# Layer 2 of a four-layer graph network on one core: transposes of the last tile's exponentials open a step, scores lie between them, four attends end it, with one step less of lag

## The chip, the cores and the metric

The kernel runs on one core of one Trainium2 chip. The time is the device time of one execution in microseconds (us). The kernel before takes 568.79 us (median of three runs, 568.32 to 570.25). The profile comes from one more execution, which took 568.13 us; the span from its first to its last instruction is 566.3 us, so 1.8 us lie around the span.

## The reference, cut to what matters

Four layers follow one another on a graph of 2048 nodes with 256 features; after each, the input is added and every row is normalised (`_layernorm`). The change is in the third and the fourth, called layer 2 and layer 3 here, which the kernel runs together, tile by tile.

```python
def _L2(x, adj):                       # the third layer
    q = x @ Wq.T + bq;  k = x @ Wk.T + bk;  v = x @ Wv.T + bv
    a = q @ k.T / sqrt(256) + adj + adj
    return softmax(a, axis=-1) @ v

def _L3(x, adj):                       # the fourth layer, 8 heads
    s = einsum('hqk,hmk->hqm', q, k) * kd ** -0.5
    s = s + 0.01 * eye - 1e16 * (1.0 - max(adj, eye))
    return einsum('hqm,hmk,hko->qo', softmax(s), v, Wo)

x = _layernorm(x + _L0(x, adj));  x = _layernorm(x + _L1(x, adj))
x = _layernorm(x + _L2(x, adj));  x = _layernorm(x + _L3(x, adj))
```

In layer 3 the mask of 1e16 leaves each node only itself wherever `adj` is below 1. The kernel proves that on the fly (`needs_general_path`) and then computes the layer as one product of a tile with a folded matrix, `wvo_sb`; the general path stands behind a branch that this input does not take.

## The kernel before

The 2048 rows are 16 tiles of 128. Layers 0 and 1 run first, until about 303 us; the change leaves them as they are. From there on a loop of steps (`over_tiles`) runs layers 2 and 3 together. Each engine runs its own list of instructions in order, written out by hand, and the lists meet only at semaphores: `wait_ge` holds an engine until another has counted so far. The first steps and the last stand unrolled, the steps between run in a hardware loop of two steps, for even and odd tiles (`s` is 0 or 1).

A float32 operand that must stay exact is split into a high and a low part, so a product takes three passes of TensorE (hi by hi, hi by lo, lo by hi). For one tile of layer 2 the work is:

- **queries** (L1215 to L1217), once for a pair of tiles, in two halves of 6 matmuls; ScalarE (L597) and VectorE (L838) split the result.
- **scores** (L1225 to L1227), four chunks of 512 columns with 6 matmuls each, each chunk in a PSUM bank of its own. VectorE adds the mask in place and takes the maximum (`mask_scores`, L832), then makes the row's shift (L959, L962). ScalarE takes the exponential of the whole tile in one instruction (L644).
- **transpose_weights** (L1313): the exponentials are transposed by TensorE, four blocks to a chunk, into two PSUM banks by turns; chunk 2 may only start when chunk 0 has been read. ScalarE writes the high part (`weights_hi`, L634), VectorE the low part (`weights_lo`, L906).
- **attend** (L1328 to L1330): 12 matmuls a chunk against the values.
- VectorE divides by the row sum and adds the input (L924, L926), takes mean and variance (L740, L744); GpSimd makes the reciprocal root (L430, L432); VectorE normalises (`norm`, L751, tile `xn`). With that, layer 2 is done.
- **transpose_rows** (L1342) and a ScalarE copy (L657) turn the rows over, **mix** (L1354) is layer 3's product, and VectorE and GpSimd add, normalise (L914, L916, L919, L466, L469, L946) and store.

Step t of TensorE in the kernel before: all four score chunks of tile t-1; then chunks 0 and 1 of the transposes of tile t-2; the rows of tile t-3; half of the queries; attend 0 of tile t-2; transposes 2; attend 1; the other half of the queries; transposes 3; attends 2 and 3; the mix of tile t-3. The exponential that ScalarE takes during step t belongs to tile t-1, the one whose scores opened the step; its transposes come a step later. In VectorE's step the four masks and the shift stand ahead of `weights_lo` of chunks 0 and 1.

Of the kernel before, what the change touches and what calls it, by code (L numbers as in the profile page):

```python
# [90 lines left out]
def tile_cols(t):  # L91
    return bass.ds(t * P, P)
# [7 lines left out]
def build(nc, x, xT, adj, adjT, adj_diag, w0, wqT, bq, wkT, bk, wvT, bv, hwk, hwq, hwv, hwvT, hwo, hwo_rows,  # L100
          ident_in, out):
    with ExitStack() as ctx:
# [129 lines left out]
        mixed_last = wide[:, 0, 0:D]  # L232

        def mixed_of(u):
            return mixed_last if isinstance(u, int) and u >= TILES - 3 else mixed

# [76 lines left out]
        def score_order(u):  # L313


            return (0, 2, 1, 3) if isinstance(u, int) and u == 0 else range(CHUNKS)

# [83 lines left out]
        def _(pool):  # L401
# [60 lines left out]
            def step2(t, s):  # L462
                if active(t, 1):
# [7 lines left out]
                if active(t, 0):  # L471
                    norm_scale(L2, t, s)
                    keep_rows(L2, t, s)

                if active(t, 1):
                    u = t - 1
                    pool.wait_ge(L2["xT"], u + 1)
                    nc.gpsimd.tensor_copy(XT[:, :, tile_cols(u)], xT_tile[:, 1 - s, :, :]).then_inc(L2["xT_all"], 1)
# [13 lines left out]
        def _(act):  # L492
# [143 lines left out]
            def step2(t, s):  # L636
                if active(t, 2):
                    weights_hi(t - 2, 0)
                    weights_hi(t - 2, 1)
                if active(t, 1):  # L640
                    u = t - 1
                    act.wait_ge(L2["nmax"], u + 1)
                    wait(act, L2["rsum"], u - 1)
                    nc.scalar.activation(raw[:, 1 - s, :], raw[:, 1 - s, :], ACT.Exp, bias=nmax[:, 1 - s, :],  # L644
                                         accum_out=wsum[:, 1 - s, :]).then_inc(L2["exp"], 1)
                pair = s == 0 and active(t, 0) and not (isinstance(t, int) and t < 2)
                if pair:
                    queries_hi(t, 0, q_out)
                if active(t, 2):
                    weights_hi(t - 2, 2)  # L650
                if active(t, 3):
                    u = t - 3
# [3 lines left out]
                    act.wait_ge(L2["q_lo"], t + 1 if active(t, 0) else TILES)  # L656
                    nc.scalar.activation(xT_tile[:, 1 - s, :, :], xT_out2, ACT.Copy).then_inc(L2["xT"], 1)  # L657
                if pair:
                    queries_hi(t, 1, q_out)
                if active(t, 2):  # L660
                    weights_hi(t - 2, 3)

            over_tiles(act, step2, lag=3, peel=4)
# [26 lines left out]
        def _(dve):  # L690
# [217 lines left out]

            def step2(t, s):
                if isinstance(t, int) and t == 2:  # L910
                    needs_general_path()
                def layer3_sum(u):
                    dve.wait_ge(L2["mixed"], u + 1)
                    nc.vector.tensor_tensor(y3[:, :], mixed_of(u), xn[:, s, :], ALU.add).then_inc(L2["y3"], 1)  # L914
                    dve.wait_ge(L2["y3"], u + 1)
                    nc.vector.bn_stats(stats3[:, :], y3[:, :]).then_inc(L2["stats3"], 1)  # L916
                    dve.wait_ge(L2["stats3"], u + 1)
                    own_instruction(dve, dve_held)
                    nc.vector.bn_aggr(mv3[:, :], stats3[:, :]).then_inc(L2["mv3"], 1)  # L919

                def layer2_sum(u, b):
                    dve.wait_ge(L2["attended"], (u + 1) * CHUNKS)
                    dve.wait_ge(L2["exp"], u + 1)
                    nc.vector.reciprocal(rsum[:, :], wsum[:, b, :]).then_inc(L2["rsum"], 1)  # L924
                    dve.wait_ge(L2["rsum"], u + 1)
                    nc.vector.scalar_tensor_tensor(ysum[:, b, :], attended, rsum[:, :], X2[:, u, :],  # L926
                                                   ALU.mult, ALU.add).then_inc(L2["y"], 1)


                last_weights = isinstance(t, int) and t == TILES + 1  # L930
                if active(t, 4) and not last_weights:
                    layer3_sum(t - 4)
                if active(t, 3):
                    layer2_sum(t - 3, 1 - s)
                if last_weights:
                    weights_lo(t - 2, 0)
                    weights_lo(t - 2, 1)
                if active(t, 3):
                    statistics(L2, t - 3, 1 - s)
                if last_weights:  # L940
                    layer3_sum(t - 4)
                if active(t, 4):
                    u = t - 4
                    dve.wait_ge(L2["rstd3"], u + 1)
                    wait(dve, L2[f"stored{s}"], (u - s) * 8)
                    nc.vector.tensor_scalar(out_tile[:, s, :], y3[:, :], mv3[:, 0:1], rstd3[:, :],  # L946
                                            ALU.subtract, ALU.mult).then_inc(L2["out"], 1)
                if active(t, 1):
# [3 lines left out]
                    for n, q in enumerate(score_order(u)):  # L952
                        if not (isinstance(t, int) and t == 1 and n < 3):
                            mask_scores(u, b, n, q)
# [537 lines left out]
```

## Time and profile before

| what | value |
|---|---|
| time, median of 3 runs | 568.79 us |
| the profiled execution | 568.13 us, span 566.3 us |
| TensorE busy | 519.4 us (92%) |
| VectorE, ScalarE, GpSimd busy | 368.6, 206.2, 112.2 us (65%, 36%, 20%) |
| chain of waits, by engine | TensorE 72%, VectorE 16%, issue 6% |
| layers 2 and 3, from 302.9 us to the end | 263.4 us, of which TensorE is busy 240.6 |

"Busy" is the share of time in which an engine has an instruction in work. Since matmuls are pipelined, the starts of neighbouring matmuls tell their cost better than their own lengths: an attend's matmul is 280 ns long but starts 120 ns after the one before. The chain of waits goes back from the last instruction to what released it, again and again, so an engine with a large share there sets the time. TensorE does so here, and VectorE where TensorE waits for it.

### The profile page before, as it was taken

How to read it: one execution, taken by the hardware profiler on the slowest of the kernel's cores; microseconds unless marked ns; L12 is line 12 of the kernel's file. 1: busy time of each engine (PE TensorE's matmuls, PEld its weight loads, DVE VectorE, ACT ScalarE, POOL GpSimd, SP SyncE). 2: the span in 40 equal slices, each digit the busy share in tenths (PEclk: the TensorE clock that was granted, in tenths of full speed). 3: DMA queues.
4: the chain of work that ended last, by engine and by line, in shares of the span. 5: the costliest groups of instructions: out<-in, count | busy, mean ns of one | idle time of the engine just before them, and what ended most of it. 6: DMA issues, size and time to landing. Idle time of an engine off the chain costs nothing.

```text
span 566.3 us, 9898 instructions
## 1 busy us (share of the span) xinstructions
PE 519.4 (92%) x3254; PEld 458.5 (81%) x3254; DVE 368.6 (65%) x742; ACT 206.2 (36%) x335; POOL 112.2 (20%) x250
## 2 busy tenths in 40 slices
PE   1989999999998999999978999999999999999983
PEld 0569998999887888888866888888888888888782
DVE  3789866777798788788635555555555545565543
ACT  3478552444515334434213223333322233332220
POOL 0332431211213223213310010111111110111112
PEclk9999999999999999999979999999999999999996
DMA  8969863544344323423400221211122222201200
GB/s 350 388 253 390 346 230 138 187 183 150 146 149 150 139 89 142 148 89 133 150 0 1 75 85 75 84 54 44 78 83 83 83 74 83 75 22 79 84 10 21
DMA packets 13271, 72.86 MB, mean 129 GB/s; under 512 B 1856, under 2 KB 4160, under 8 KB 5184
## 3 DMA queue, kind: packets, MB, share of 16 engines
q1 hardware_dynamic: 12240, 68.04, 32.5%
q10 hardware_dynamic: 1008, 4.52, 2.0%
q8 instruction: 13, 0.21, 0.2%
q14 instruction: 10, 0.08, 0.0%
HBM read 70.46 MB, written 2.10 MB: 128 GB/s over the span
## 4 chain that ended last, share of the span: by engine, by line
PE 72%; DVE 16%; issue 6%; POOL 2%; ACT 1%; DMA 1%; DVEq 1%; ACTq 0%; POOLq 0%
PE psum L1155 11%; PE psum L1328 6%; PE psum L1225 5%; PE psum L1227 5%; PE psum L1226 5%; PE psum L1330 5%; PE psum L1329 5%; PE psum L1139 3%; PE psum L1138 3%; PE psum L1137 3%; DVE part_lo L906 3%; DVE XT_low L761 3%; PE psum L1354 3%; PE psum L1313 2%; PE psum L1092 2%
## 5 line engine op out<-in xcount | busy, mean ns | idle before, releaser
L1155 PE MATMUL psum<-X,incidences 128*128 128x256 f32 x512 | 118.0, 380 | 1.8 <-DVE incidences L766 1.8
L1155 PEld LDWEIGHTS psum<-X,incidences 128*128 128x128 f32 x512 | 93.9, 190 | 13.6 <-issue 2.7
L634 ACT ACTIVATE part_hi<-psum 128x512 fp32r<-128x512 f32 x64 | 36.5, 596 | 156.0 <-PE psum L1313 155.7
L1328 PE MATMUL psum<-opA_hi,part_hi 128*128 128x256 f32 x256 | 77.9, 304 | 13.1 <-DVE part_lo L906 12.8
L1330 PE MATMUL psum<-opA_hi,part_lo 128*128 128x256 f32 x256 | 72.2, 282 | 0.0
L1329 PE MATMUL psum<-opA_lo,part_hi 128*128 128x256 f32 x256 | 72.2, 282 | 0.0
L906 DVE TENSOR_TENSOR part_lo<-psum,part_hi 128x512 fp32r<-128x512 f32 x64 | 42.6, 687 | 34.3 <-ACT part_hi L634 34.2
L1328 PEld LDWEIGHTS psum<-opA_hi,part_hi 128*128 128x128 f32 x256 | 48.6, 190 | 19.2 <-issue 15.7
L1137 PE MATMUL psum<-opA_hi,part_hi 128*128 128x256 f32 x192 | 54.6, 284 | 0.0
L1138 PE MATMUL psum<-opA_lo,part_hi 128*128 128x256 f32 x192 | 54.3, 283 | 0.0
L1139 PE MATMUL psum<-opA_hi,part_lo 128*128 128x256 f32 x192 | 54.3, 283 | 0.0
L1225 PE MATMUL psum<-keyT_hi,q_hi 128*128 128x512 f32 x128 | 54.1, 423 | 0.0
L832 DVE CUSTOM_DVE_ANT_0 raw<-psum,raw 128x512 f32<-128x512 f32 x64 | 43.1, 689 | 12.5 <-PE psum L1227 11.5
L1227 PE MATMUL psum<-keyT_hi,q_lo 128*128 128x512 f32 x128 | 51.2, 400 | 0.0
L1226 PE MATMUL psum<-keyT_lo,q_hi 128*128 128x512 f32 x128 | 51.2, 400 | 0.0
L1329 PEld LDWEIGHTS psum<-opA_lo,part_hi 128*128 128x128 f32 x256 | 48.8, 191 | 0.1
L1330 PEld LDWEIGHTS psum<-opA_hi,part_lo 128*128 128x128 f32 x256 | 48.7, 190 | 0.0
L430 POOL TENSOR_TENSOR veps<-mv,ln_eps 128x1 f32<-128x1 f32 x48 | 13.6, 282 | 163.1 <-DVE mv L744 163.1
L550 ACT ACTIVATE part_hi<-raw 128x512 fp32r<-128x512 f32 x48 | 30.0, 630 | 42.1 <-PE psum L1139 42.1
L735 DVE TENSOR_TENSOR part_lo<-raw,part_hi 128x512 fp32r<-128x512 f32 x48 | 32.3, 688 | 13.3 <-ACT part_hi L550 12.1
L766 DVE TENSOR_TENSOR incidences<-raw,XT_low 128x1024 f32<-128x1024 f32 x32 | 39.2, 1225 | 1.1
L761 DVE SCALAR_TENSOR_TENSOR XT_low<-raw,psum 128x1024 f32<-128x1024 f32 x32 | 38.8, 1212 | 0.0
(182 smaller groups left out, 1036.7 us busy)
## 6 DMA issues: line engine op xcount, KB each, us to landing
raw<-adjT_dram SPq DMA_DIRECT2D x30, 1024.0 KB, 4.8
raw<-adj_dram SPq DMA_DIRECT2D x22, 1024.0 KB, 4.8
X<-adj_dram SPq DMA_DIRECT2D x6, 1024.0 KB, 5.7
X<-adjT_dram SPq DMA_DIRECT2D x2, 1024.0 KB, 15.7
XT<-xT_dram ACTq DMA_DIRECT2D x1, 2048.0 KB, 19.3
X<-x_dram SPq DMA_DIRECT2D x2, 1024.0 KB, 6.6
out_dram<-out_tile SPq DMA_DIRECT2D x16, 128.0 KB, 1.7
stage<-hwvT_dram ACTq DMA_DIRECT2D x1, 512.0 KB, 6.4
```

Source lines behind the costliest of these rows:

```text
L761: nc.vector.scalar_tensor_tensor(heads[:, cols].rearrange("p (j i) -> p j i", i=P), part.rearrange("p (j i) -> p j i", i=P), 0.0, rc_out[s ...
L906: nc.vector.tensor_tensor(part_lo[:, q, :], bank[q % 2][:, :], f32(part_hi[:, q, :]), ALU.subtract).then_inc(L2["w_lo"], 1)
L1137: nc.tensor.matmul(acc_weighted[s], hi, opA_hi[:, j, :], start=j == 0, stop=False)
L1138: nc.tensor.matmul(acc_weighted[s], hi, opA_lo[:, j, :], start=False, stop=False)
L1139: last = nc.tensor.matmul(acc_weighted[s], lo, opA_hi[:, j, :], start=False, stop=False)
L1155: last = nc.tensor.matmul(acc_weighted[s], inc[s][:, j * P:(j + 1) * P], X[:, j, :], start=j == 0, stop=j == TILES - 1)
L1225: nc.tensor.matmul(wide[:, q, :], q_hi[:, c, cols], keyT_hi[:, c, keys], start=c == 0, stop=False)
L1226: nc.tensor.matmul(wide[:, q, :], q_hi[:, c, cols], keyT_lo[:, c, keys], start=False, stop=False)
L1227: last = nc.tensor.matmul(wide[:, q, :], q_lo[:, c, cols], keyT_hi[:, c, keys], start=False, stop=c == DC - 1)
L1328: nc.tensor.matmul(attended, hi, opA_hi[:, j, :], start=j == 0, stop=False)
L1329: nc.tensor.matmul(attended, hi, opA_lo[:, j, :], start=False, stop=False)
L1330: last = nc.tensor.matmul(attended, lo, opA_hi[:, j, :], start=False, stop=j == TILES - 1)
```

## The change

It puts the four engines' lists of layers 2 and 3 in another order. No arithmetic is added and none is left out.

- TensorE's step t now opens with transposes 0 and 1 of tile t-1; then come score chunks 0 and 1 of tile t, transposes 2, score chunk 2, the rows of tile t-2, transposes 3, score chunk 3, the first half of the next pair's queries (odd steps), the mix of tile t-2, and four attends of tile t-1 in a row, with the second half of the queries between the second and the third.
- The exponential of tile t is now needed when step t+1 begins; the four attends of step t lie between.
- VectorE's step starts with the sum and the statistics of tile t-2, then interleaves `weights_lo`, `norm`, layer 3's sum and the masks as TensorE's new order brings them. ScalarE and GpSimd follow.
- The lag from a tile's scores to its store is one step shorter, and the special place for the last tiles' mix (`mixed_last`) goes. Two more steps at the end are unrolled (`tail=2`).

```diff
 # GpSimd (in step2)
+                if active(t, 0):
+                    norm_scale(L2, t, s)
+                    keep_rows(L2, t, s)
                 if active(t, 1):
                     u = t - 1
                     pool.wait_ge(L2["mv3"], u + 1)
...
 # ScalarE
+                if active(t, 1):
+                    for q in range(CHUNKS - 1):
+                        weights_hi(t - 1, q)
                 if active(t, 2):
+                    u = t - 2
...
+                    nc.scalar.activation(xT_tile[:, s, :, :], xT_out2, ACT.Copy).then_inc(L2["xT"], 1)
+                if active(t, 1):
+                    weights_hi(t - 1, CHUNKS - 1)
+                if pair is not None:
+                    queries_hi(pair, 0, q_out)
+                if active(t, 0):
+                    act.wait_ge(L2["nmax"], t + 1)
...
+                if pair is not None:
+                    queries_hi(pair, 1, q_out)
 # VectorE
+                if active(t, 2):
+                    layer2_sum(t - 2, s)
+                    statistics(L2, t - 2, s)
+                if active(t, 1):
+                    weights_lo(t - 1, 0)
+                if active(t, 2):
+                    norm(L2, t - 2, s)
                 if active(t, 3):
+                    layer3_sum(t - 3, 1 - s)
+                if active(t, 1):
+                    weights_lo(t - 1, 1)
+                if active(t, 0):
+                    dve.wait_ge(L2[f"in{s}"], loaded(t, s))
+                    wait(dve, L2["mx"], t)
+                    mask_scores(t, s, 0, 0)
+                    mask_scores(t, s, 1, 1)
...
+                    layer3_norm(t - 3, 1 - s)
                 if active(t, 1):
+                    weights_lo(t - 1, 2)
+                if active(t, 0):
+                    mask_scores(t, s, 2, 2)
+                if active(t, 1):
+                    weights_lo(t - 1, 3)
+                if active(t, 0):
+                    mask_scores(t, s, 3, 3)
+                    row_shift(t, s)
+                if pair is not None:
+                    for o in range(DC):
+                        queries_lo(pair, o, q_out)
 # TensorE
+                if weighed:
+                    transpose_weights(t - 1, 1 - s, 0)
+                    transpose_weights(t - 1, 1 - s, 1)
+                if scored and s == 0:
+                    pe.wait_ge(L2["q_lo"], t + DC)
+                if scored and not first:
+                    score_chunk(t, s, 0)
+                    score_chunk(t, s, 1)
+                if weighed:
+                    transpose_weights(t - 1, 1 - s, 2)
+                if scored:
+                    score_chunk(t, s, 2)
                 if active(t, 2):
+                    all_read = t + 2 - s if scored else TILES
+                    transpose_rows(t - 2, s, min(all_read, TILES) if isinstance(t, int) else all_read)
+                if weighed:
+                    transpose_weights(t - 1, 1 - s, 3)
+                if scored:
+                    score_chunk(t, s, 3)
+                if pair is not None:
+                    wait(pe, L2["xT"], t - 1)
+                    queries(pair, 0, q_out)
+                if active(t, 2):
+                    mix(t - 2, s)
+                if weighed:
...
+                    attend(t - 1, 0)
+                    attend(t - 1, 1)
+                if pair is not None:
+                    queries(pair, 1, q_out)
+                if weighed:
+                    attend(t - 1, 2)
+                    attend(t - 1, 3)
```

Three places show how instructions stand in a row now. The first is TensorE in an odd step, just ahead of the loop. Before: the end of the scores, the transposes of chunks 0 and 1 (`ident,raw`), the rows (`ident,xn`), and at once attend 0.

```order
L1227 MATMUL psum<-keyT_hi,q_lo 128x512
L1313 MATMUL psum<-ident,raw 128x128 x8
L1342 MATMUL psum<-ident,xn 128x128 x2
L1328 MATMUL psum<-opA_hi,part_hi 128x256
L1329 MATMUL psum<-opA_lo,part_hi 128x256
L1330 MATMUL psum<-opA_hi,part_lo 128x256
L1328 MATMUL psum<-opA_hi,part_hi 128x256
L1329 MATMUL psum<-opA_lo,part_hi 128x256
```
Now, in the same step: transposes 2, score chunk 2 (`keyT`, `q`), the rows, transposes 3, and the start of score chunk 3.

```order
L1291 MATMUL psum<-ident,raw 128x128 x4
L1220 MATMUL psum<-keyT_hi,q_hi 128x512
L1221 MATMUL psum<-keyT_lo,q_hi 128x512
L1222 MATMUL psum<-keyT_hi,q_lo 128x512
L1220 MATMUL psum<-keyT_hi,q_hi 128x512
L1221 MATMUL psum<-keyT_lo,q_hi 128x512
L1222 MATMUL psum<-keyT_hi,q_lo 128x512
L1314 MATMUL psum<-ident,xn 128x128 x2
L1291 MATMUL psum<-ident,raw 128x128 x4
L1220 MATMUL psum<-keyT_hi,q_hi 128x512
```
What read the transposes at once before (an attend) has moved to the step's end, and scores stand after each group of transposes.

The second place is VectorE, at the beginning of a step near the end of the tiles. Before: layer 3's sum (`vf`), layer 2's sum (`ysum`) and statistics, layer 3's output, then the masks (`raw,mx`).

```order
L914 TENSOR_TENSOR vf<-psum,xn 128x256
L916 BN_STATS stats<-vf 128x6
L919 BN_AGGR mv<-stats 128x2
L924 RECIPROCAL rsum<-wsum 128x1
L926 SCALAR_TENSOR_TENSOR ysum<-psum,rsum,X 128x256
L740 BN_STATS stats<-ysum 128x6
L744 BN_AGGR mv<-stats 128x2
L946 TENSOR_SCALAR out_tile<-vf,mv,rstd 128x256
L832 ISA raw,mx<-psum,raw 128x512
L832 ISA mx 128x1
L832 ISA raw,mx<-psum,raw 128x512
L832 ISA mx 128x1
```
Now: layer 2's sum and statistics, `part_lo` of chunk 0, the normalised rows `xn`, layer 3's sum, `part_lo` of chunk 1, then the first masks.

```order
L905 RECIPROCAL rsum<-wsum 128x1
L907 SCALAR_TENSOR_TENSOR ysum<-psum,rsum,X 128x256
L733 BN_STATS stats<-ysum 128x6
L737 BN_AGGR mv<-stats 128x2
L899 TENSOR_TENSOR part_lo<-psum,part_hi 128x512
L744 TENSOR_SCALAR xn<-ysum,mv,rstd 128x256
L913 TENSOR_TENSOR vf<-psum,xn 128x256
L915 BN_STATS stats<-vf 128x6
L918 BN_AGGR mv<-stats 128x2
L899 TENSOR_TENSOR part_lo<-psum,part_hi 128x512
L825 ISA raw,mx<-psum,raw 128x512
L825 ISA mx 128x1
```
Two of the four `part_lo` have moved ahead of all masks, and `xn` and layer 3's sum stand between those two.

The third is TensorE in the last step that transposes exponentials (tile 15), with the semaphores waited for. Before:

```order
L1313 MATMUL psum<-ident,raw 128x128 [waits l2_w_lo,l2_exp]
L1313 MATMUL psum<-ident,raw 128x128 x3
L1313 MATMUL psum<-ident,raw 128x128 [waits l2_w_lo]
L1313 MATMUL psum<-ident,raw 128x128 x3
L1328 MATMUL psum<-opA_hi,part_hi 128x256 [waits l2_w_lo,l2_y3,l2_y]
L1329 MATMUL psum<-opA_lo,part_hi 128x256
```
Now:

```order
L1291 MATMUL psum<-ident,raw 128x128 [waits l2_w_lo,l2_exp]
L1291 MATMUL psum<-ident,raw 128x128 x3
L1291 MATMUL psum<-ident,raw 128x128 [waits l2_w_lo]
L1291 MATMUL psum<-ident,raw 128x128 x3
L1291 MATMUL psum<-ident,raw 128x128 [waits l2_w_lo]
L1291 MATMUL psum<-ident,raw 128x128 x3
L1314 MATMUL psum<-ident,xn 128x128 [waits l2_q_lo,l2_xT,l2_xn]
L1314 MATMUL psum<-ident,xn 128x128
L1291 MATMUL psum<-ident,raw 128x128 [waits l2_w_lo]
L1291 MATMUL psum<-ident,raw 128x128 x3
L1323 MATMUL psum<-wvo_sb,xT_tile 128x256 [waits l2_y,l2_y3,l2_xT]
```
There are no scores left in this step, so all four groups of transposes stand one behind the other, and the attends follow only after the mix.

## Rows read from the trace of the kernel before

**Rows 1.** The page's groups: line, names, count | busy, mean ns | idle before, releaser.

```profile
L1328 PE MATMUL psum<-opA_hi,part_hi 128*128 128x256 f32 x256 | 77.9, 304 | 13.1 <-DVE part_lo L906 12.8
...
L634 ACT ACTIVATE part_hi<-psum 128x512 fp32r<-128x512 f32 x64 | 36.5, 596 | 156.0 <-PE psum L1313 155.7
...
L906 DVE TENSOR_TENSOR part_lo<-psum,part_hi 128x512 fp32r<-128x512 f32 x64 | 42.6, 687 | 34.3 <-ACT part_hi L634 34.2
...
L832 DVE CUSTOM_DVE_ANT_0 raw<-psum,raw 128x512 f32<-128x512 f32 x64 | 43.1, 689 | 12.5 <-PE psum L1227 11.5
```
**Rows 2.** Timeline of TensorE, two steps: start, length (us), line, count [idle before].

```profile
404.19 1.03 PE L1313 MATMUL psum<-ident,raw 128*128 128x128 f32 x8
...
405.20 0.36 PE L1215 MATMUL psum<-keyT_hi,m_hi 128*128 x1
...
406.54 0.36 PE L1328 MATMUL psum<-opA_hi,part_hi 128*128 128x256 f32 x1 [0.38 <-DVE part_lo L906]
...
408.05 0.60 PE L1313 MATMUL psum<-ident,raw 128*128 128x128 f32 x4
...
408.40 0.36 PE L1328 MATMUL psum<-opA_hi,part_hi 128*128 128x256 f32 x1
...
408.60 0.28 PE L1329 MATMUL psum<-opA_lo,part_hi 128*128 128x256 f32 x1
...
409.92 0.28 PE L1215 MATMUL psum<-keyT_hi,m_hi 128*128 x1
...
410.64 0.60 PE L1313 MATMUL psum<-ident,raw 128*128 128x128 f32 x4
...
412.73 0.39 PE L1328 MATMUL psum<-opA_hi,part_hi 128*128 128x256 f32 x1
...
414.26 1.02 PE L1354 MATMUL psum<-wvo_sb,xT_tile 128*128 128x256 f32 x4
...
414.94 0.58 PE L1225 MATMUL psum<-keyT_hi,q_hi 128*128 128x512 f32 x1
...
415.36 0.39 PE L1226 MATMUL psum<-keyT_lo,q_hi 128*128 128x512 f32 x1
...
420.72 1.03 PE L1313 MATMUL psum<-ident,raw 128*128 128x128 f32 x8
...
423.07 0.36 PE L1328 MATMUL psum<-opA_hi,part_hi 128*128 128x256 f32 x1 [1.09 <-DVE part_lo L906]
...
436.45 1.03 PE L1313 MATMUL psum<-ident,raw 128*128 128x128 f32 x8
```
**Rows 3.** Timelines of TensorE and VectorE around the end of an attend.

```profile
318.37 0.28 PE L1330 MATMUL psum<-opA_hi,part_lo 128*128 128x256 f32 x1
...
318.48 0.39 PE L1225 MATMUL psum<-keyT_hi,q_hi 128*128 128x512 f32 x1
...
319.98 0.18 DVE L744 BATCH_NORM_AGGREGATE mv<-stats 128x2 f32<-128x6 f32 x1
```
**Rows 4.** Timelines of TensorE and ScalarE, last scores of tile 0, its exponential.

```profile
302.45 0.39 PE L1227 MATMUL psum<-keyT_hi,q_lo 128*128 128x512 f32 x1
302.89 0.50 PE L1225 MATMUL psum<-keyT_hi,q_hi 128*128 128x512 f32 x1
...
304.20 2.01 ACT L644 ACTIVATE raw<-raw,nmax 128x2048 f32<-128x2048 f32 x1 [2.17 <-DVE nmax L962]
...
306.11 0.18 ACT L644 ACTIVATION_READ_ACCUMULATOR raw<-raw,nmax 128x1 f32 x1
```
**Rows 5.** Timelines of TensorE and VectorE, last attend of the kernel, last `xn`.

```profile
554.11 0.28 PE L1330 MATMUL psum<-opA_hi,part_lo 128*128 128x256 f32 x1
...
556.98 0.41 DVE L751 TENSOR_SCALAR xn<-ysum,mv,rstd 128x256 f32<-128x256 f32 x1 [0.71 <-POOL rstd L432]
```
**Rows 6.** Busy time by stretch: sum, PE, PEld, DVE, ACT, POOL, PEclk, DMA, GB/s.

```profile
287.80:291.20 3.40, 0.00 (x0) 0.00 (x0) 2.53 (x10) 0.84 (x2) 1.64 (x3) 0.84 0.00 0
291.20:296.60 5.40, 5.38 (x16) 4.55 (x17) 1.12 (x3) 0.54 (x2) 0.40 (x1) 0.50 0.00 0
```

More of the change, by code:

```diff
@@ L636, in step2 @@
             def step2(t, s):
+                pair = next_pair(t, s)
+                if active(t, 1):
+                    for q in range(CHUNKS - 1):
+                        weights_hi(t - 1, q)
                 if active(t, 2):
[L638 to L652, printed above, removed]
+                    u = t - 2
                     act.wait_ge(L2["xT_ps"], u + 1)
@@ L1288, in _, with transpose_weights @@
             pe.wait_ge(L1["value_lo"], TILES)
-            def step2(t, s):
-                if isinstance(t, int) and t == 2:
+            def transpose_weights(v, b, q):
+                if q == 0:
+                    pe.wait_ge(L2["exp"], v + 1)
+                wait(pe, L2["w_lo"], v * CHUNKS + q - 1)
+                for k in range(SUB):
+                    j = q * SUB + k
+                    last = nc.tensor.transpose(bank[q % 2][:, k * P:(k + 1) * P],
+                                               raw[:, b, j * P:(j + 1) * P], ident[:, :])
+                last.then_inc(L2["tr_ps"], 1)
@@ new lines, in attend @@
+            def attend(v, q):
+                if q == 0:
+                    wait(pe, L2["y"], v)
+                    wait(pe, L2["y3"], v - 1)
+                pe.wait_ge(L2["w_lo"], v * CHUNKS + q + 1)
+                for k in range(SUB):
+                    j = q * SUB + k
+                    hi, lo = (part[:, q, k * P:(k + 1) * P] for part in (part_hi, part_lo))
+                    nc.tensor.matmul(attended, hi, opA_hi[:, j, :], start=j == 0, stop=False)
+                    nc.tensor.matmul(attended, hi, opA_lo[:, j, :], start=False, stop=False)
+                    last = nc.tensor.matmul(attended, lo, opA_hi[:, j, :], start=False, stop=j == TILES - 1)
+                last.then_inc(L2["attended"], 1)
@@ new lines, in transpose_rows, with mix @@
+            def transpose_rows(u, b, queries_read):
+                pe.wait_ge(L2["xn"], u + 1)
+                wait(pe, L2["xT"], u)
+                pe.wait_ge(L2["q_lo"], queries_read)
+                for c in range(DC):
+                    last = nc.tensor.transpose(xT_out2[:, c, :], xn[:, b, c * P:(c + 1) * P], ident[:, :])
+                last.then_inc(L2["xT_ps"], 1)
+            def mix(u, b):
+                pe.wait_ge(L2["xT"], u + 1)
+                wait(pe, L2["y3"], u)
+                pe.wait_ge(L2["y"], u + 1)
+                for c in range(DC):
+                    last = nc.tensor.matmul(mixed, xT_tile[:, b, c, :], wvo_sb[:, c, :],
+                                            start=c == 0, stop=c == DC - 1)
+                last.then_inc(L2["mixed"], 1)
@@ L1384, in step2 @@
-                if active(t, 3) and not last_steps:
-                    mix(t - 3)
-            over_tiles(pe, step2, lag=3, peel=4)
+                    score_chunk(t, s, 0)
[6 more added lines that the diff above has]
+                if scored and not first:
+                    score_chunk(t, s, 0)
+                    score_chunk(t, s, 1)
```

210 lines of the change are left out of this document (55 added, 155 removed).

## The prediction

> **What bounds the kernel now.** I read the page's busy shares and the chain of waits first: TensorE is busy 92% of the span and holds 72% of the chain, so TensorE's own row of matmuls sets the time, and a change can win only what TensorE waits for. The page's groups come next. Among TensorE's groups in layers 2 and 3 nearly all idle time stands in one: the first matmul of an attend, 13.1 us, 12.8 of it until VectorE's `part_lo` [rows 1]. That view counts a pause only where nothing is in the pipe, so the timeline of two steps has to tell the rest.
>
> There I count from start to start [rows 2]. Two steps last from 404.19 to 436.45, 32.26 us. The eight transposes and the rows take 1.01 (404.19 to 405.20). Then come six query matmuls, worth 0.80, so attend 0 could begin at 406.00; it begins at 406.54. In the odd step the eight transposes and the rows end at 421.73 and attend 0 begins at 423.07. Attend 3 comes at 412.73, where transposes 3 (0.35 from 410.64) and attend 2 (1.52) allow 412.51. So 0.54, 1.34 and 0.22 us are lost at three places, and the like of the last again in the odd step. The reason is the same each time: transposes stand right ahead of what uses them, and ScalarE's 596 ns and VectorE's 687 ns [rows 1] have to pass in between. In the even step the queries cover a part of it.
>
> **The change, part by part.** It removes no instruction from TensorE's loop and adds none. It moves work so that scores lie between transposes and between an exponential and its use. I price a step anew from the same rows [rows 2], as if nothing had to be waited for:
>
> - transposes 0 and 1 with the rows 1.01; transposes 2 and 3, each 0.35 (408.05 to 408.40), 0.70;
> - 24 score matmuls: 23 of them from 415.36 to 420.72, so 0.233 each, 5.59;
> - mix 0.68 (414.26 to 414.94);
> - four attends: eleven matmuls from 408.60 to 409.92, so 0.12 each, 48 make 5.76;
> - restarts: the first matmul after float32 work costs extra. After transposes it is 0.08 (408.40 to 408.60 against 0.12), after the mix 0.19 (414.94 to 415.36 against 0.233). The new step has three of the first kind and one of the second, 0.43.
>
> Sum 14.17 us; with a pair's two query halves (0.72 each, 409.92 to 410.64) 15.61. Two steps 29.78 against 32.26: 2.48 us less.
>
> Transposes followed by scores do not occur in the trace. The bounds are 0 and the 0.19 after the mix; I take the 0.08 after transposes, since what goes before is the same instruction. Three a step over 14 steps make -3.4 and +4.6 us for the ends.
>
> Whether nothing has to be waited for is a matter of VectorE's new order. Let a step begin at 0. By the price list transposes 2 are due at 3.75 (0.87, two score chunks of 1.40, a restart), the rows at 5.58, transposes 3 at 5.72, the next step at 14.17 or 15.61. An attend's last matmul ends 0.17 after the next instruction starts, and mean and variance are there at 1.68 (318.48 to 320.16) [rows 3]. `part_lo` 0 follows, done at 2.37; transposes 2 need it at 3.75. The normalised rows are done 3.00 after the attend's end (554.39 to 557.39) [rows 5], at 3.17, and are due at 5.58. Layer 3's sum comes next, three instructions of the kind that took 1.5 together with the division [rows 3], so 4.67 at the latest; `part_lo` 1 ends at 5.36. Transposes 3 are due at 5.72: the margin is 0.36, the thinnest of all. From there VectorE has two masks of 0.69 [rows 1], layer 3's output 0.41 (like the row in [rows 5]), `part_lo` 2, mask 2, `part_lo` 3, mask 3, done at 9.9. From the end of the last score to the exponential 1.36 passed with one mask in it (302.84 to 304.20), and the exponential took 2.09 to 306.29 [rows 4]; so it ends at about 12.7. The next step needs it at 14.17, 1.5 us later; in an odd step ScalarE's first query part comes before the exponential, but the queries give 1.44 more. So I cost VectorE's, ScalarE's and GpSimd's moves at nothing: TensorE's scores and attends hide them.
>
> SP's list is as before. A tile's `raw` is loaded once its buffer's last transposes are done, now some 6 us into a step, and its first mask comes over one step later, so the loads keep their cover. GpSimd now makes layer 2's root before layer 3's; what stands behind it there, layer 3's root, is needed only after the second mask.
>
> **The two ends.** Step 1 begins at 302.89 [rows 4]. Two score chunks end at 305.8, the exponential of tile 0 at 306.29, and transposes 0 and 1 run to 307.2. Here no scores lie ahead of transposes 2, which wait for `part_lo` 0: 0.35 of transposes, ScalarE 0.60, VectorE 0.69 and the handing over (0.4 as an estimate from [rows 4], 302.84 to 304.20) give 308.4. Then 0.35, scores, 0.35, scores, queries and attends follow, to 319.2. Steps 2 to 15 make 14 x 14.17 + 6 x 1.44 = 207.0, so step 16 begins at 526.2. It has no scores to hide anything: transposes 2 start at 2.4, the rows at 3.2, transposes 3 when `part_lo` 1 is there, at 5.4. Then 0.35, mix 0.68, 0.19 and attends 5.76: 12.4 us. The last attend ends at 538.75. In the trace it ended at 554.39 [rows 5], and 11.9 us followed up to the span's end; nothing in the new order makes that end longer, as layer 3's sum of tile 14 is done while tile 15 is turned over. So the span ends at 550.65, 15.65 us earlier, and the time is 568.13 - 15.65 = **552.5 us**. The profiled execution lies 0.66 under the median, less than the doubt in any term.
>
> **The rivals.**
>
> *TensorE's clock falls in step 16.* In the trace TensorE did nothing from 287.8 to 291.2, and the next 5.4 us of dense matmuls ran at a granted clock of 0.50, the lower level of 1.2 GHz [rows 6]. In step 16 it has 1.7 us of work in the first 5.4. Against it: no pause there is longer than 2.2. The price is half of such a dense stretch, 2.7 us: 555.2. The Trainium skill (TensorE: Matmul & The Clock Gate, "Why this matters for your kernels") speaks against leaving the array idle between bursts, because the clock goes back to half; by that rule it would be 555.2, and the row agrees for a pause of 3.4 us. For pauses broken by transposes these rows say nothing.
>
> *Transposes 3 wait in each step.* The margin of 0.36 goes if GpSimd's answer or VectorE's in-order list is 1 us later than laid out; `xn` and layer 3's sum stand ahead of `part_lo` 1. Then 0.64 in 14 steps, 9 us: 561.5. Against it stands that the 3.00 of [rows 5] contain GpSimd's answer.
>
> *The waits only move.* The order is new, but each step loses its 1.1 or so at transposes 2 and 3 instead of at the attends: 568. This is also the case in which the change does not do what it says. It needs `part_lo` 0 and 1 both over 1 us late, against two margins.
>
> *The exponential comes too late, and the kernel is slower.* One step less of lag means that the scores, masks, shift and exponential of a tile have to fit into the step that transposes the tile before. If the chain on VectorE ends x later than laid out, an even step waits x - 1.5 and an odd one x - 2.9. Two steps have 2.24 to lose (15.65 over seven), so it decides from x = 3.3 on; at 4 the loss is 3.6 in each of seven pairs, 25 us: 578. For it speaks that VectorE has ten instructions in a row between the step's start and the shift, each behind a handover; against it, that a third more time than the rows give would be needed.
>
> **How the numbers follow.** My forecast 0.52, with a range of its own of 549 to 557 (the two ends of the restarts); the clock 0.18; transposes 3 waiting 0.18; the waits moved 0.05; the late exponential 0.07. A range of 549 to 562 leaves out the last two and a little at either end, 0.2. A difference under 0.3% (1.7 us) can't be told from none in this kernel. The first three cases are faster, 0.88, with 0.01 of the fourth 0.89; same 0.04; slower 0.07.
>
> **What would show it.** In the new profile two steps last 29.8 us, from one exponential to the one after the next; the idle time ahead of attends by `part_lo` is gone; transposes start 0.06 after scores end; the exponential ends over 1 us before its transposes. The first matmul of a score chunk after transposes shows the restart. Step 16 shows pauses of about 1.5 and 2 us, and the windows there the clock. I am wrong if transposes show waits for `part_lo` or for the exponential in every pair, or if steps last as long as before.

## The result and the profile after

The changed kernel takes 553.4 us (median of 4 runs, 551.0 to 556.3) against 569.5 us (median of 4, 568.3 to 570.7) for the kernel before in the same runs: a ratio of 0.972, interval 0.966 to 0.978. The forecast was 552.5 us in a range of 549 to 562. The profiled execution is one of the quicker ones: 551.4 us, a span of 549.6 us against 566.3.

On the profile's page of the changed kernel these are busy times, the share of the chain of waits, TensorE's granted clock in 40 slices, and the group of an attend's first matmul (L1303; it was L1328 in [rows 1], where the 13.1 us of idle time stood):

```profile
PE 512.4 (93%) x3254; PEld 456.3 (83%) x3254; DVE 362.7 (66%) x742; ACT 210.1 (38%) x335; POOL 109.5 (20%) x250
PEclk9999999999999999999997999999999999999997
PE 78%; DVE 12%; issue 4%; POOL 2%; ACT 1%; DMA 1%; DVEq 0%; ACTq 0%; POOLq 0%
L1303 PE MATMUL psum<-opA_hi,part_hi 128*128 128x256 f32 x256 | 75.2, 294 | 0.0
```

No idle time is left ahead of the attends. What TensorE still waits for from 296 us on, with releaser, sum, times and longest:

```profile
PE psum L1291 <- DVE part_lo L899: 3.5, 3, 1.3
PE psum L1314 <- DVE xn L744: 2.9, 1, 2.9
PE psum L1274 <- DVE xT_lo L867: 1.3, 1, 1.3
PE psum L1323 <- ACT xT_tile L643: 0.5, 1, 0.5
PE psum L1291 <- ACT raw L651: 0.4, 1, 0.4
```

All of these lie ahead of layer 2, in step 1 or behind the last score: none lies between 319 and 526 us. The timeline of TensorE shows a pair of steps, each opened by eight transposes (L1291), and the start of a score chunk behind them:

```profile
378.88 1.03 PE L1291 MATMUL psum<-ident,raw 128*128 128x128 f32 x8
393.05 1.03 PE L1291 MATMUL psum<-ident,raw 128*128 128x128 f32 x8
393.84 0.48 PE L1220 MATMUL psum<-keyT_hi,q_hi 128*128 128x512 f32 x1
394.16 0.39 PE L1221 MATMUL psum<-keyT_lo,q_hi 128*128 128x512 f32 x1
398.77 0.60 PE L1291 MATMUL psum<-ident,raw 128*128 128x128 f32 x4
408.66 1.03 PE L1291 MATMUL psum<-ident,raw 128*128 128x128 f32 x8
```

14.17 and 15.61, together 29.78 us, where [rows 2] had 32.26. The first score matmul takes 0.32 to its successor, 0.09 over the usual 0.233. In the same step VectorE's `part_lo` 1 and ScalarE's exponential:

```profile
397.27 0.66 DVE L899 TENSOR_TENSOR part_lo<-psum,part_hi 128x512 fp32r<-128x512 f32 x1
402.47 2.01 ACT L651 ACTIVATE raw<-raw,nmax 128x2048 f32<-128x2048 f32 x1 [0.39 <-DVE nmax L932]
```

`part_lo` 1 ends at 397.93, 0.84 us ahead of transposes 3 (398.77); the exponential ends at 404.57 (with its accumulator's read), 4.1 us ahead of the next step.

The last tile's step has the two pauses that the prediction laid out:

```profile
526.35 1.03 PE L1291 MATMUL psum<-ident,raw 128*128 128x128 f32 x8
528.68 0.66 PE L1291 MATMUL psum<-ident,raw 128*128 128x128 f32 x4 [1.29 <-DVE part_lo L899]
531.15 0.66 PE L1291 MATMUL psum<-ident,raw 128*128 128x128 f32 x4 [1.26 <-DVE part_lo L899]
541.36 0.44 PE L1314 MATMUL psum<-ident,xn 128*128 128x128 f32 x2 [2.94 <-DVE xn L744]
```

One thing is not explained by this profile. The four times stand at two levels, 551.0 and 551.4 against 555.4 and 556.3, with a mean granted clock of 0.987 and 0.977.

### The profile page after: what moved, and what is told of

Same layout as the page of the kernel before. It is cut to its first block, busy times and chain, and to the rows that moved or that the text cites. A ratio compares the mean times of both kernels' runs of the same rounds, so it can differ in the third digit from the quotient of the medians.

```text
span 549.6 us, 9836 instructions
## 1 busy us (share of the span) xinstructions
PE 512.4 (93%) x3254; PEld 456.3 (83%) x3254; DVE 362.7 (66%) x742; ACT 210.1 (38%) x335; POOL 109.5 (20%) x250
## 4 chain that ended last, share of the span: by engine, by line
PE 78%; DVE 12%; issue 4%; POOL 2%; ACT 1%; DMA 1%; DVEq 0%; ACTq 0%; POOLq 0%
PE psum L1150 11%; PE psum L1305 6%; PE psum L1303 6%; PE psum L1304 6%; PE psum L1220 5%; PE psum L1221 5%; PE psum L1222 5%; PE psum L1291 5%; PE psum L1134 3%; PE psum L1133 3%; PE psum L1132 3%; DVE XT_low L754 3%; PE psum L1323 3%; PE psum L1087 2%; PE psum L1062 2%
## 5 line engine op out<-in xcount | busy, mean ns | idle before, releaser
L1303 PE MATMUL psum<-opA_hi,part_hi 128*128 128x256 f32 x256 | 75.2, 294 | 0.0
L429 POOL TENSOR_TENSOR veps<-mv,ln_eps 128x1 f32<-128x1 f32 x48 | 11.9, 248 | 300.0 <-DVE mv L737 300.0
L1220 PE MATMUL psum<-keyT_hi,q_hi 128*128 128x512 f32 x128 | 55.4, 433 | 0.0
L1132 PE MATMUL psum<-opA_hi,part_hi 128*128 128x256 f32 x192 | 54.6, 284 | 0.0
L1303 PEld LDWEIGHTS psum<-opA_hi,part_hi 128*128 128x128 f32 x256 | 49.1, 192 | 0.4
L905 DVE RECIPROCAL rsum<-wsum 128x1 f32<-128x1 f32 x16 | 2.6, 164 | 58.7 <-PE psum L1305 58.7
L651 ACT ACTIVATE raw<-raw,nmax 128x2048 f32<-128x2048 f32 x16 | 32.1, 2006 | 23.5 <-DVE nmax L932 23.4
```

The source lines that it names most:

```text
L1132: nc.tensor.matmul(acc_weighted[s], hi, opA_hi[:, j, :], start=j == 0, stop=False)
L1220: nc.tensor.matmul(wide[:, q, :], q_hi[:, c, cols], keyT_hi[:, c, keys], start=c == 0, stop=False)
L1303: nc.tensor.matmul(attended, hi, opA_hi[:, j, :], start=j == 0, stop=False)
```

## Experiments

**Is the gain the cover or the shorter lag?** The change does two things at once: it puts scores between the transposes and their users, and it shortens the lag by a step. The first experiment takes the kernel before and adds the cover alone, and that for transposes 0 and 1.

```diff
 # TensorE, kernel before, step t
+                        for q in range(CHUNKS):
+                            if q == CHUNKS - 1:
+                                transpose_weights(0)
+                                transpose_weights(1)
                             pe.wait_ge(L2["masked"], (u - 1) * CHUNKS + q + 1)
                             scores(u, 1 - s, q)
...
 # VectorE
+                        if n == CHUNKS - 1 and active(t, 2):
+                            weights_lo(t - 2, 0)
+                            weights_lo(t - 2, 1)
...
                             mask_scores(u, b, n, q)
...
-                if active(t, 2) and not last_weights:
-                    weights_lo(t - 2, 0)
-                    weights_lo(t - 2, 1)
```

> The kernel before, with its lag of two steps, but with transposes 0 and 1 between score chunks 2 and 3 of the same step, and the low halves 0 and 1 on VectorE ahead of mask 3. If the gain is the cover of attend 0's wait (0.54 and 1.34 us in a pair of steps before), a pair takes 32.26 - 1.88 + 2 restarts of 0.09 = about 30.55 us, and 7.5 pairs take some 12.8 us off: 556 to 558 us, with attend 3's wait of 0.22 still there in a pair. If the gain comes from the shorter lag (one step less at the end), the time stays at 566 to 570 us.

It gained nothing: 570.7 us, ratio 1.003 (0.9995 to 1.007). That is the time expected if the gain came from the shorter lag, but the trace gives another reason. ScalarE and TensorE in one step, first of the kernel before, where the instruction behind the last score starts at 388.47, then of this kernel, where it starts at 388.72:

```profile
390.10 2.01 ACT L644 ACTIVATE raw<-raw,nmax 128x2048 f32<-128x2048 f32 x1
392.32 0.60 PE L1313 MATMUL psum<-ident,raw 128*128 128x128 f32 x4
392.95 0.60 ACT L634 ACTIVATE part_hi<-psum 128x512 fp32r<-128x512 f32 x1 [0.76 <-PE psum L1313]
```

```profile
390.35 2.01 ACT L644 ACTIVATE raw<-raw,nmax 128x2048 f32<-128x2048 f32 x1 [2.17 <-DVE nmax L965]
390.37 0.60 PE L1304 MATMUL psum<-ident,raw 128*128 128x128 f32 x4
392.35 0.58 ACT L634 ACTIVATE part_hi<-psum 128x512 fp32r<-128x512 f32 x1
393.70 0.39 PE L1319 MATMUL psum<-opA_hi,part_hi 128*128 128x256 f32 x1 [0.87 <-DVE part_lo L906]
409.27 0.38 PE L1215 MATMUL psum<-keyT_hi,m_hi 128*128 x1 [0.86 <-ACT xT_tile L657]
```

The exponential begins 1.63 us later in both. What comes forward is transposes 2: in the kernel before they started 2.22 us after the exponential, here 0.02. The high half 2 (L634), whose transposes end at about 390.7, now stands behind the exponential until 392.35, and attend 2 waits 0.87. In the other step of the pair the copy `xT_tile` stands behind it and the queries wait 0.86. A pair takes 32.30 us: the waits only moved. So the cover alone is not enough.

The second experiment keeps the old lag and that cover, and moves one instruction: the exponential goes to the end of ScalarE's step.

```diff
 # ScalarE, kernel of the experiment above
-                    nc.scalar.activation(raw[:, 1 - s, :], raw[:, 1 - s, :], ACT.Exp, bias=nmax[:, 1 - s, :],
-                                         accum_out=wsum[:, 1 - s, :]).then_inc(L2["exp"], 1)
...
                 if active(t, 2):
                     weights_hi(t - 2, 3)
...
+                    nc.scalar.activation(raw[:, 1 - s, :], raw[:, 1 - s, :], ACT.Exp, bias=nmax[:, 1 - s, :],
+                                         accum_out=wsum[:, 1 - s, :]).then_inc(L2["exp"], 1)
```

> The kernel e3_cover_old_lag (old lag, transposes 0 and 1 between score chunks 2 and 3) with one edit more: the exponential stands last in ScalarE's step, behind the high half 3. In e3 a pair of steps took 32.30 us with two waits of 0.87 us (attend 2 on a low half, the queries on xT), both behind the exponential of 2.0 us on ScalarE. If the gain needs both the cover and an exponential that no operand of the step stands behind, the two waits go and a pair takes 32.30 - 1.74 = about 30.6 us: some 12 us off, lowest runs at 553 to 556 us. If the old lag itself bounds the pair, it stays at 32 us and the lowest runs at 565 to 567 us.

Here the gain is: 551.7 us at the least, median 555.7, ratio 0.977 (0.973 to 0.981), a span of 549.8 against the changed kernel's 549.6. The lowest run is 1.3 us under the expected 553 to 556, and the interval leaves open whether the gain is over 2%. A pair takes 30.31 us (transposes start at 382.19, 396.59, 412.50), and TensorE waits for nothing in the loop. So what pays is that no operand of a step stands behind either its own transposes or the exponential. The exponential's move without the cover was not run; in the kernel before, the high half 2 begins 0.76 us after ScalarE has become free (the third row above), so it didn't stand behind the exponential there. The lag itself is nearly free:

| kernel | pair of steps, us | transposes 0 of tile 15 | its rows, last on TensorE but the mix | span |
|---|---|---|---|---|
| before | 32.26 | 543.20 | 557.45 | 566.3 |
| cover, old lag | 32.30 | 542.01 | 556.25 | 564.5 |
| the same, exponential last | 30.31 | 527.88 | 542.10 | 549.8 |
| changed | 29.78 | 526.35 | 541.36 | 549.6 |

With the new lag a pair is 0.53 shorter, but the last tile's step is longer (15.01 against 14.22 from its first transposes to its rows), as no scores are left to cover it. The end behind those rows is 0.54 longer too, mostly as the last mix took 1.77 against 1.13. (Layer 2 begins within 0.7 us at the same time in these four, at 302.08 to 302.77.)

**How thin is the margin at transposes 3?**

```diff
 # VectorE, changed kernel
+                    if active(t, 3):
+                        for n in range(3):
+                            nc.vector.tensor_tensor(incidences[:, s, n * BLK:(n + 1) * BLK],
+                                                    X2[:, 0:2, :].rearrange("p t d -> p (t d)"),
+                                                    X2[:, 2:4, :].rearrange("p t d -> p (t d)"), ALU.add)
                     weights_lo(t - 1, 1)
```

> The changed kernel with three additions of 128x512 on VectorE (result unused) ahead of the low half 1 in each step from the fourth to step 15, 13 steps. At about 0.6 us each the low half 1 ends 1.8 us later. If its margin ahead of transposes 3 is the 0.84 us that the trace shows, transposes 3 now wait about 0.9 us in each of the 13 steps: 11 to 14 us more, 562 to 567 us. If VectorE has no such thin place there and only the exponential's margin of 2.5 and 4.1 us counts, nothing moves: 551 to 556 us.

572.0 us, 567.9 at the least, over the 562 to 567 that were expected. In one step:

```profile
405.06 1.86 DVE L955 TENSOR_TENSOR incidences<-X 128x512 f32<-128x512 f32 x3
407.58 0.66 PE L1296 MATMUL psum<-ident,raw 128*128 128x128 f32 x4 [0.85 <-DVE part_lo L899]
```

The margin is what the trace showed. 1.86 us more on VectorE, less the margin of 0.84, leave 1.02; transposes 3 start 1.23 us after the rows (406.35 to 407.58) where it was 0.21 (398.56 to 398.77), so 1.02 later. The profile shows only 0.85 of that as idle time, since the rows are still in the pipe at first, and the odd step grew from 15.61 to 16.67 (transposes at 400.84 and 417.51). The idle time in the 13 steps is 0.69 to 0.93 each, 10.95 together. The edit adds to VectorE in step 16 too, where the second wait is 3.06 instead of 1.26 (and the clock, 1.00 before it, stands at 0.50 behind it). That makes about 1.1 in 13 steps and 1.8 in the last, 16 us; between the lowest runs lie 16.3 (567.9 against 551.6 in the same set).

**Where do two levels come from?** The prediction's first rival was a clock that falls in step 16. These three runs tell that place from others.

> The changed kernel as it is, to see whether its times stand at two levels, as the first four did (551.0 and 551.4; 555.4 and 556.3, at a mean granted clock of 0.987 and 0.977). Both theories expect both levels again, some 4.5 us apart, the higher one with the lower mean clock. If a profile falls on the higher level: by the theory that the clock falls in the pauses of step 16, the clock row is 1.00 until about 526 us after the span's start and 0.50 somewhere between 526 and 538; by the rival, that it falls elsewhere, the attends of step 16 stand at 1.00 and the low stretch is around 288 to 310.

```diff
 # TensorE, changed kernel, step 16, ahead of transposes 2 and of transposes 3
+                if isinstance(t, int) and t == TILES:
+                    busy(5)
...
+            def busy(n):
+                for _ in range(n):
+                    nc.tensor.matmul(wide[:, 0, :], q_hi[:, 0, 0:P], keyT_hi[:, 0, 0:BLK], start=True, stop=True)
```

> The changed kernel with five idle-filling matmuls of 512 columns (result unused, about 0.22 us apart in the trace, 1.1 us together) ahead of transposes 2 and again ahead of transposes 3 in step 16 alone, whose waits there are 1.29 and 1.26 us. If the higher level comes from the clock falling in these pauses: every run at 551 to 552 us with a mean clock of 0.987 or more, no second level. If the clock falls elsewhere: two levels as before, 551 and 556. If the pauses have no part in the time at all, the lower level moves by no more than 0.4 us in either case.

The unchanged copy's six runs: 551.6 and 552.6, then 554.9, 556.3, 556.5 and 557.9 us. Its profile fell on the higher level (span 556.1), and neither theory named the place. TensorE's windows in that execution, then in the changed kernel's first profile (stretch, its length, busy, granted clock, DMA share, GB/s):

```profile
85.00:90.00 5.00, 3.46 (x16) 0.82 0.44 184
90.00:95.00 5.00, 5.00 (x25) 0.50 0.64 210
95.00:100.00 5.00, 5.00 (x31) 0.66 0.00 0
```

```profile
85.00:90.00 5.00, 3.69 (x26) 1.00 0.43 177
90.00:95.00 5.00, 5.00 (x44) 1.00 0.61 210
95.00:100.00 5.00, 5.00 (x44) 1.00 0.08 18
```

The clock fell to its lower level, 1.2 GHz, at about 88 us and stayed there until about 98, in the first layer, which the change doesn't touch. In both executions TensorE waited 1.6 us there for `xT_tile` and then ran small float32 matmuls; in one the clock fell behind that and in the other it didn't. Step 16 stood at 1.00 in both. The slower execution lies 0.22 us behind at the end of the pause (86.53 against 86.31) and 4.94 later on (172.20 against 167.26), so that fall costs 4.7 us. A second fall costs 1.6, early in the second layer: TensorE waited 1.92 us for `xT_lo`, the clock stood at 0.59 and 0.56 from 180 to 184, and the distance grew to 6.55 (184.33 against 177.78). In the first profile the clock stayed at 1.00 behind the same wait. With step 16 filled, four runs were at 550.8 to 552.2 and two at 554.7 and 555.5: both levels stayed, so step 16 is not their source. The next run fills the pause at 85 us instead, with the changed step 16 left as it is.

```diff
 # TensorE, first layer, ahead of the folded weights' products
+                    for _ in range(13):
+                        nc.tensor.matmul(bank[1][:, 0:D], ident_r[:, :], opA_hi[:, t, :], start=True, stop=True)
                     fold_products()
```

> The changed kernel with 13 idle-filling matmuls of 256 columns (result unused, 0.12 us apart in the trace, 1.6 us together) in the 1.6 us for which TensorE waits at 84.5 to 86.3 us, ahead of the products of the folded weights, in a part that the change does not touch. In the slower execution of e1_after the granted clock fell from 1.00 to 0.50 at about 88 us and stayed there until about 97; in the faster one it stayed at 1.00. If that fall is what makes the second level, it is gone: all runs at 550.5 to 552.5 us, mean clock 0.985 or more, no run at 555 to 558. If the fall comes whatever TensorE did in this pause, the two levels stay, 551 and 556.

Six runs between 551.6 and 552.0 us: the higher level is gone, and the median is 551.8. Two other kernels in the same set, without the fill, still had it (555.4 and 556.2 below; 549.4 and 550.5 against 544.7), so the place of the 4.7 us is settled for this kernel. Why the clock falls behind this pause in some executions and not in others stays open, and no run fills the pause of 1.92 us.

**Do fewer turns from transposes to scores pay?** In this run the four score chunks stand in a row, and behind them the rows and transposes 2 and 3. ScalarE's high half 2 moves behind the copy `xT_tile` (not shown).

```diff
 # TensorE, changed kernel, steps 2 to 15
-                    score_chunk(t, s, 0)
-                    score_chunk(t, s, 1)
+                    for q in range(CHUNKS):
+                        score_chunk(t, s, q)
...
+                    if scored and not first:
+                        transpose_weights(t - 1, 1 - s, 2)
                     transpose_weights(t - 1, 1 - s, 3)
 # VectorE
                     mask_scores(t, s, 3, 3)
                     row_shift(t, s)
+                if late and active(t, 1):
+                    weights_lo(t - 1, 2)
+                    weights_lo(t - 1, 3)
```

> The changed kernel with the four score chunks of a step in a row (steps 2 to 15), then the rows and transposes 2 and 3, so that TensorE turns from transposes to other work twice less in a step. If each such turn costs the 0.087 us that the trace shows (0.32 us from the transposes to the next start, against 0.233 between score matmuls), a pair takes 29.76 - 0.35 = about 29.4 us and the kernel 2.4 us less at the same clock: lowest runs at 548.5 to 549.5 us. If the low halves 2 and 3, which now stand behind the masks on VectorE, come late for attends 2 and 3, the pair takes more than 29.76 us: 552 us and over.

No. The lowest run is 550.7, and a pair takes 29.78 us (377.40 to 407.18), as before. The start behind transposes is saved twice, but eight transposes in a row take 0.79 to 0.87 where two groups of four take 0.36 each, and the first query matmul behind them takes 0.20 instead of 0.12 in the odd step. The expectation counted the turn and not the longer row of transposes.

This kernel's step 16 is that of the changed kernel, with the same two pauses, and in its profile the prediction's first rival did occur:

```profile
526.00:528.00 2.00, 0.73 (x5) 1.00 0.00 0
528.00:530.00 2.00, 0.74 (x4) 0.84 0.00 0
530.00:532.00 2.00, 2.00 (x9) 0.50 0.19 66
532.00:534.00 2.00, 2.00 (x15) 0.81 0.00 0
```

From the first transposes of tile 15 to its rows it took 16.50 us (524.83 to 541.33) against 15.01 at a clock of 1.00: a price of 1.5 us. In three other profiles with the same two pauses (the changed kernel's two and that of the filled pause at 85 us) the clock stayed at 1.00 there.

**Can the ends be covered too?** With layers 2 and 3 dense, what is left stands at the ends and in the pauses of the first layers. The run reorders step 1 and the last two steps; `busy` is the row of unused matmuls from above. It also takes layer 2's reciprocal ahead of the wait for the attends, in every step (not shown); a pair still takes 29.78 us (346.03 to 375.81).

```diff
 # TensorE, step 1: three chunks, then transposes 0, 1, then chunk 3
+                    for q in range(CHUNKS - 1):
+                        score_chunk(t, s, q)
 # TensorE, step 16, behind transposes 0 and 1
+                    for q in range(CHUNKS):
+                        if q < 2:
+                            transpose_weights(t - 1, 1 - s, q + 2)
+                        if q == 2:
+                            transpose_rows(t - 2, s, TILES)
+                        attend(t - 1, q)
+                    busy(4)
+                    mix(t - 2, s, 1)
+                    busy(6)
 # VectorE, step 16
+                    layer2_sum(t - 2, s)
+                    layer3_add(t - 3, 1 - s)
+                    weights_lo(t - 1, 0)
+                    weights_lo(t - 1, 1)
+                    statistics(L2, t - 2, s)
+                    weights_lo(t - 1, 2)
+                    norm(L2, t - 2, s)
...
```

> The changed kernel with other ends only. Step 1: three score chunks ahead of the first transposes (its wait of 0.98 us and the one of 0.40 us covered). Step 16: each attend right behind the transposes that it needs, low halves 0 and 1 ahead of the statistics, tile 14's mixing behind the last attend, and idle-filling matmuls between there and tile 15's rows and mixing. By the rows of the changed kernel: step 1 saves 1.2 to 1.4 us; the last attend ends some 2.5 to 3 us earlier (12.4 us of step 16 become 9.5 to 10), and the mixing of the last tile, 1.77 us at half the clock, takes 1 us less: together 4.5 to 5.5 us, lowest runs at 545.5 to 547 us. If the waits of step 16 only move to attends 2 and 3 (their low halves come late): 548.5 to 550 us.

544.7 us at the least, 0.8 under the range expected, median 546.1, ratio 0.962 (0.957 to 0.966). From tile 15's transposes to its rows:

```profile
523.28 1.03 PE L1334 MATMUL psum<-ident,raw 128*128 128x128 f32 x8
525.29 0.66 PE L1334 MATMUL psum<-ident,raw 128*128 128x128 f32 x4 [0.97 <-DVE part_lo L902]
535.35 0.38 PE L1357 MATMUL psum<-ident,xn 128*128 128x128 f32 x2
536.21 1.13 PE L1370 MATMUL psum<-wvo_sb,xT_tile 128*128 128x256 f32 x4
```

12.07 us instead of 15.01, and the rows to the span's end 7.55 instead of 8.24: the mix runs at 1.13 where it took 1.77. Step 1 takes 14.77 instead of 16.59 (its `ones` matmul to step 2's transposes). These are 5.45 us of the 6.7 by which the spans differ; the rest lies ahead of layer 2 (its `ones` matmul at 301.49 against 302.73), where the clock was low for a shorter time in this execution: from the end of the pause at 288 us to that matmul it took 10.43 us instead of 11.52.

The last two runs fill that place: the pause at 288 us of [rows 6], behind which the clock is low, for some 3 to 6 us, in every profile of the kernels above. Both contain the new ends and the fill at 85 us; the first has the scores in a row besides, the second not.

```diff
 # TensorE, second layer, step 16, ahead of the values of tile 14
+                    for _ in range(25):
+                        nc.tensor.matmul(bank[1][:, 0:D], m_hi[:, 0, 0:P], keyT_hi[:, 0, 0:2 * P], start=True, stop=True)
```

> The ends of e6_ends, the scores in a row of e5_contiguous, the idle-filling matmuls of e9_fill_fold ahead of the folded weights' products, and 25 more of 256 columns (3.0 us at 0.12 us each) in the pause of 3.42 us at 287.9 to 291.4 us, between layers 1 and 2, behind which the granted clock stood at 0.50 until 296.7. There 6 matmuls of the values take 0.215 us each and 9 of the scores 0.427 where they take 0.12 and 0.233 at 1.00: 2.3 us less if the clock holds. Lowest run of e6 544.72, so 541.8 to 542.8 us, in all rounds alike if both places were what made the runs differ. If the clock falls there whatever TensorE did in the pause: 544.2 to 545 us.

> As e10_all without the scores in a row, which took 0.3 us off at most (549.4 and 548.9 us of span against 549.6 and 549.2): 542 to 543 us, within 0.5 us of e10_all. If the scores in a row and the other edits hinder each other, this one is the faster by more than 0.5 us.

543.25 us (542.2 to 543.7) and 543.22 us (542.4 to 544.0), both 0.9545 (0.952 to 0.957) of the kernel before, without a second level in six runs each. In the second:

```profile
288.00:290.00 2.00, 2.00 (x20) 1.00 0.00 0
290.00:292.00 2.00, 1.55 (x13) 1.00 0.00 0
292.00:294.00 2.00, 2.00 (x13) 1.00 0.00 0
```

The mean granted clock is 0.995 to 0.999 in all its runs. From the end of the pause to layer 2 it now takes 8.98 us (291.69 to 300.67) where the changed kernel took 11.52 (291.21 to 302.73), and the lowest run is 2.3 us under that of the ends alone, as expected. The Trainium skill (TensorE: Matmul & The Clock Gate, "Why this matters for your kernels") asks that long idle gaps between bursts of matmuls be avoided, because the clock then goes back to half. The pause of 3.4 us here agrees. The pause of 1.6 us at 85 us is shorter than the gaps that the section means, and the clock fell behind it in some executions all the same; there the measurement decides.

## Why the prediction was right, and where it was not

- **A pair of steps.** 29.78 forecast, 29.78 measured: the price list of single rows held, and nothing was waited for between 319 and 526 us. The restart taken over from the attends, 0.08, measured 0.09 ahead of scores. That the median, 553.4, lies only 0.9 over the forecast is in part chance: two of its four runs are on the higher level, for which the forecast has no term, and six more runs of the same kernel have a median of 555.6.
- **VectorE's order.** Two margins were understated. `part_lo` 1 is done 4.88 us into the step (5.36 forecast), so the margin is 0.84 and not 0.36, still the thinnest; the exponential ends 2.5 and 4.1 us early and not 1.5 and 2.9. That of `part_lo` 0 was overstated, 1.25 measured against 1.38. Up to `xn` the list held (3.18 against 3.17). It then gave 1.50 to layer 3's sum, a time that also held a division; from the end of `xn` to the start of `part_lo` 1 it took 1.04. In part that is overlap: VectorE's next instruction starts 0.33 after `xn`, where 0.41 is its length, and the list added whole lengths.
- **The ends.** Step 1 ended at 319.3 (319.2 forecast) and step 16 began at 526.35 (526.2). In it transposes 2 came after 2.33 (2.4), the rows after 3.10 (3.2), transposes 3 after 4.80 (5.4, mis-sized by the same sum). The tail of 11.9 us behind the last attend measured 11.2: that of [rows 5] held rows and mix at a low clock (0.69 and 2.07 us long, granted 0.59 and 0.50 from 556 to 560), which here took 0.44 and 1.77 (granted 0.91 from 541 to 543, 0.50 behind that). Together the span came 1.05 us under the forecast, 0.34 of it up to the last attend's end.
- **The rival of the clock.** Its mechanism exists: of the four profiles with the two pauses of 1.3 us it occurred in one, at 1.5 us where 2.7 was named. As the prediction applied the rule that it quotes there, the fall should have come; in three of the four it did not. The step that treated the clock looked in the wrong place: what moves this kernel by 4.7 us between executions is a pause in the first layer, which the change leaves alone and which the prediction didn't look at, and in one slower profile a pause in the second layer adds 1.6.
- **Why it pays.** The prediction laid the waits to transposes standing right ahead of their users. That is half of it. The cover alone moved the waits behind the exponential, the outcome that the prediction gave to its rival "the waits only move". The exponential's new place on ScalarE, behind everything that TensorE waits for within the step, is the other half; the prediction counted it as a risk and at nothing on the gain's side.
- **The late exponential** and **transposes 3 waiting** didn't occur; the second does when VectorE gets 1.86 us more.

## What to carry to other kernels

When a wait is filled, ask which in-order queue the released work now meets: here the long exponential on ScalarE took the place of the wait until it stood behind everything that TensorE needed in that step. In this kernel a shorter lag was worth little by itself, since what it saved in the loop went to the ends, where nothing covers; order the first and the last step apart from the loop. If the times of one kernel stand at levels, compare the granted clock stretch by stretch over the whole span before explaining them by the change.

## What was not expected of the hardware

The same pause of 1.6 us in the same instruction list was followed by a stretch at the lower clock in one execution and not in another, at a cost of 4.7 us; a pause of 1.92 us likewise, at 1.6. The two pauses of 1.3 us in the last step were followed by it in one of four profiles. And a wait on TensorE costs more than the idle time that the profile shows: transposes that started 1.02 us late showed 0.85.
